# A Mamba block with a mixture-of-experts feed-forward on one core: the first sequence's opening in token halves, and the feed-forward's steps ahead of the projections

## The chip, the cores and the metric

One core of one Trainium2 chip runs the kernel. The metric is the device time of the program in microseconds (us). The core has a matmul engine (TensorE, PE in the rows; its weight loads are the row PEld), a vector engine (VectorE, DVE), an activation engine (ScalarE, ACT), a general engine (GpSimd, POOL) and a sync engine (SyncE, SP) that here only issues DMAs. SBUF is the working memory, PSUM the eight banks that TensorE writes. All data is float32. A float32 matmul shows in the trace as two MATMUL records.

## The reference, cut to what matters

Four sequences of 512 tokens, 128 features each. The layer is a selective state-space (Mamba) block, then a feed-forward layer, both with a residual:

```python
x = x + mamba(layernorm(x))
x = x + ffn(layernorm(x))

# mamba: E = 256 inner channels, N = 16 states, K = 4 taps, R = 8
xn = layernorm(x) * ln_g + ln_b
u, z = split(xn @ W_in)
u2 = silu(causal_conv(u, conv_w) + conv_b)            # 4 taps along the tokens
dt_lo, B, C = split(u2 @ W_xp)                         # 8, 16 and 16 columns
dt = softplus(dt_lo @ W_dt + b_dt)
h[t] = exp(dt[t] * A) * h[t-1] + dt[t] * u2[t] * B[t]  # for each channel and state
y[t] = sum over states of h[t] * C[t], plus D * u2[t]
out = x + res_scale * ((y * silu(z)) @ W_out)
# ffn: silu(x@sw1)*(x@sw3)@sw2, plus two experts of eight for each token (a fixed hash), gelu
```

## The kernel before, in words

**Units.** The recurrence is the bulk of the work. Its 4 sequences x 16 steps are 64 units. In the first three sequences a unit is one half of the channels (128) by two states by 512 tokens; the last sequence is cut in token halves, with four states a unit. For a unit g:

- ScalarE writes two rows of decays, exp(dt x A), into a ring of five PSUM banks called `decay` (`decay_row`, L555, or L560 and L563 in the last sequence).
- GpSimd multiplies `wdt` (dt x u2) by the broadcast rows of B into `drive`, two units ahead of use (`unit`, L449).
- VectorE runs two scans over the tokens (L995; L1000 with a carried state) and multiplies the result by the rows of C into `hc` (L1027, L1032). In units 1, 5, 10 and 13 of each sequence GpSimd does that multiply, into `hcp` (L462).
- TensorE adds the products of all states in the bank `yacc` by matmuls with the identity (`accumulate`, L790), and D x u2 by a diagonal matrix (L784). It adds the unit before, so it stands behind VectorE.

After eight units a channel half is complete and VectorE multiplies `yacc` by silu(z) into `yg` (steps y0 and y1, L1093). TensorE's first `accumulate` of the next half waits for that. For unit 0 the rows of B and C come from TensorE (row0 to row3, L869); for all others the rows `small` go to a scratch in DRAM (L396, step bc_out of SP) and come back broadcast to 128 partitions in 16 DMAs of 512 KB (`bcbc`, L376).

**The order of the work** is written out by hand. Each engine has a list FIRST, then for each unit what EARLY, PROJ (the projections of the next sequence), FFN (the feed-forward of the sequence before) and TAIL name for it, then LAST; the generator `order` puts them in a row, and each engine runs its row strictly in this order. In a unit the steps of PROJ come before those of FFN. PROJ's number is counted from the start of the sequence before the one that is projected, FFN's from the start of the one after.

**The opening (FIRST, sequence 0).** SP loads x in two DMAs of 64 partitions for each sequence, and `w_in`. ScalarE's queue first loads the convolution taps, broadcast to 128 partitions (`taps`, a view of `yg`, 512 KB, L519), then four small vectors. VectorE takes the statistics of x (ln1, L962 to L1043), GpSimd raises to the power -0.5 (fac1, L479), VectorE normalises (xn, L1061), TensorE transposes (tr1, L831), ScalarE copies to `xnT` with the gain and bias (L652). The taps are folded in the weights on VectorE (w_conv, L1047, four instructions), so that the convolution and the projection are four shifted matmuls for each half of the channels (u0a to u1b, L843, 512 tokens each). ScalarE applies silu (L570). TensorE makes the 40 rows dt_lo, B, C (xd, L858), ScalarE copies them to `small` (L685), TensorE makes dt (L864), ScalarE applies softplus (L584), VectorE makes `wdt` (L323) and the first `drive` (L1080). Between them VectorE prepares sequences 1 to 3 (three times ln1 and three times xn). `warm` are matmuls without use (L812).

**Banks.** Two PSUM banks (`bank`) form a ring for all matmul results that another engine reads. `take` waits until the use before last of the ring has been read (the semaphore `freed`, raised by the reader), so the order of the steps also says which step waits for which reader. In steps s0, s1, g0, g1 (L897) g0 takes the bank of s0 and waits for ScalarE's silu of it (L707).

**The feed-forward** of a sequence, by TensorE's steps: wo (output projection, L877), VectorE adds the residual (L1102) and takes statistics, GpSimd fac2, ScalarE xn2 (L695), then tr2 (transposes, L890) and ScalarE's copy to `xT` (L700), s and g (L897, read by L707 and L732), GpSimd's product hs (L502), the experts eu (L916, gelu L741), fo0 (L923) which needs hs, fo1 and fo2 (L932), bt (transposes back, L940) and VectorE's `res` (L1126).

## Time and profile before

| | us |
|---|---|
| three timed runs: lowest, median, highest | 284.12, 284.46, 286.36 |
| the profiled execution, its own time | 286.05 |
| its span, first to last instruction | 284.3 |
| busy: TensorE, weight loads | 247.5 (87%), 143.2 |
| busy: VectorE | 242.8 (85%) |
| busy: GpSimd | 221.6 (78%) |
| busy: ScalarE | 203.6 (72%) |

The busy shares are means over stages with different limits. "Idle before" and the name behind "<-" say how long an engine stood before an instruction, and which one ended that. The TensorE clock is given as the share of full speed that was granted: 1.00 is 2.4 GHz, 0.50 is 1.2 GHz. The chain of waits is followed backwards from the last instruction to whatever released each one.

### The profile page before, as it was taken

Reading aid. Unit: us, or ns where it says so; the run is one execution under the profiler, and the core shown is the slowest. Engines: PE = TensorE matmul, PEld = TensorE weight load, DVE = VectorE, ACT = ScalarE, POOL = GpSimd, SP = SyncE. Lnnn points to the kernel's source line nnn. Section 1 sums busy time; section 2 is a strip of 40 time slices with the busy share of each in tenths; the row PEclk is TensorE's granted clock in tenths of the full one; section 3 lists DMA queues with packets and bytes.
Section 4 is the critical chain, followed back from the end, with each engine's and each line's share of the span. In section 5 each row is a group of like instructions: output and inputs, shape, how many; then the busy total and the mean of one; then the engine's idle time right before and its main releaser. Section 6 shows DMA issues by size and latency. Waiting matters only on the chain.

```text
span 284.3 us, 3187 instructions
## 1 busy us (share of the span) xinstructions
PE 247.5 (87%) x900; PEld 143.2 (50%) x900; DVE 242.8 (85%) x345; ACT 203.6 (72%) x355; POOL 221.6 (78%) x136
## 2 busy tenths in 40 slices
PE   1799699999999998499999989589997678798984
PEld 1545244447464453144554534235495356586873
DVE  2864999969999999998899789999799999899621
ACT  1306678898878666997978819999984897769142
POOL 4152699978999989798999897799949999974020
PEclk9989889999999999869999999999999999999999
DMA  7841999145989000367493001658760100001001
GB/s 184 191 121 44 326 393 387 52 128 167 266 281 335 7 1 9 129 213 279 143 301 120 0 12 37 223 202 314 212 235 11 26 0 1 3 0 37 2 1 37
DMA packets 25519, 38.58 MB, mean 136 GB/s; under 512 B 1743, under 2 KB 8708, under 8 KB 25501
## 3 DMA queue, kind: packets, MB, share of 16 engines
q1 hardware_dynamic: 25104, 37.72, 41.3%
q10 hardware_dynamic: 300, 0.59, 0.8%
q8 instruction: 7, 0.11, 0.2%
q0 software_dynamic: 96, 0.07, 0.1%
q14 instruction: 12, 0.09, 0.1%
HBM read 37.06 MB, written 1.31 MB: 135 GB/s over the span
## 4 chain that ended last, share of the span: by engine, by line
PE 55%; DVE 22%; ACT 8%; issue 8%; DMA 3%; POOL 2%; SPq 0%; DVEq 0%; ACTq 0%; POOLq 0%
PE yacc L790 26%; PE bank L843 11%; DVE decay L995 9%; PE yacc L806 2%; DVE h_sb L995 2%; PE yacc L784 2%; PE bank L897 2%; DMA xin<-in_L_attn_x_dram 2%; DVE h_sb L1000 2%; ACT decay L563 1%; DVE stat L962 1%; ACT decay L555 1%; PE bank L923 1%; PE bank L858 1%; PE bank L877 1%
## 5 line engine op out<-in xcount | busy, mean ns | idle before, releaser
L449 POOL TENSOR_TENSOR drive<-wdt,bcbc 128x1024 f32<-128x1024 f32 x63 | 147.4, 2361 | 19.7 <-DMA bcbc<-bc_scratch 11.3
L995 DVE TENSOR_TENSOR_SCAN decay<-decay,drive 128x512 f32<-128x512 f32 x82 | 95.8, 1212 | 4.0 <-POOL drive L449 2.9
L790 PE MATMUL yacc<-hc,ident 128*128 128x512 f32 (+1 forms) x240 | 93.0, 519 | 4.3 <-DVE hc L1032 2.1
L555 ACT ACTIVATE decay<-dt,a_neg 128x512 f32<-128x512 f32 x96 | 62.0, 680 | 20.0 <-DVE hc L1027 10.3
L790 PEld LDWEIGHTS yacc<-hc,ident 128*128 128x128 f32 x240 | 44.6, 193 | 39.4 <-issue 28.9
L1027 DVE TENSOR_TENSOR hc<-decay,bcbc 128x1024 f32<-128x1024 f32 x37 | 45.3, 1224 | 1.1
L462 POOL TENSOR_TENSOR hcp<-h_sb,bcbc 128x1024 f32<-128x1024 f32 x16 | 37.8, 2362 | 4.7 <-DVE h_sb L995 2.5
L995 DVE TENSOR_TENSOR_SCAN h_sb<-decay,drive 128x512 f32<-128x512 f32 x28 | 32.7, 1206 | 0.9 <-ACT decay L555 0.9
L843 PE MATMUL bank<-xnT,w_conv 128*128 128x512 f32 x64 | 32.0, 650 | 1.7 <-DVE w_conv L1047 1.1
L563 ACT ACTIVATE decay<-dt,a_neg 128x255 f32<-128x255 f32 (+1 forms) x64 | 27.0, 460 | 5.3 <-DVE hc L1027 4.2
L790 PE MATMUL yacc<-hcp,ident 128*128 128x512 f32 (+1 forms) x80 | 30.3, 509 | 0.2 <-POOL hcp L462 0.2
L540 ACT ACT_TABLE_LOAD x18 | 23.1, 1283 | 1.4
L843 PEld LDWEIGHTS bank<-xnT,w_conv 128*128 128x128 f32 x64 | 13.0, 207 | 18.7 <-issue 18.5
L790 PEld LDWEIGHTS yacc<-hcp,ident 128*128 128x128 f32 x80 | 15.0, 190 | 13.2 <-issue 10.5
L1000 DVE TENSOR_TENSOR_SCAN decay<-decay,h_end,drive 128x256 f32<-128x256 f32 x24 | 16.0, 737 | 0.2 <-DVE res L1126 0.2
L589 ACT ACT_TABLE_LOAD x12 | 15.4, 1283 | 0.3
L897 PE MATMUL bank<-xT,w_s 128*128 128x512 f32 x24 | 11.6, 608 | 3.0 <-ACTq L711 2.8
L1032 DVE TENSOR_TENSOR hc<-decay,bcbc 128x512 f32<-128x512 f32 x20 | 12.9, 686 | 0.3
L479 POOL TENSOR_TENSOR both<-both,k_mhalf 128x4 f32<-128x4 f32 (+1 forms) x2 | 3.3, 1660 | 11.5 <-DVE inv L1043 11.5
L890 PE MATMUL bank<-ident,xn 128*128 128x128 f32 x16 | 3.2, 320 | 9.4 <-ACTq L586 7.2
L570 ACT ACTIVATE u<-bank,cols 128x512 f32<-128x512 f32 x8 | 5.5, 688 | 7.7 <-PE bank L843 7.4
L877 PE MATMUL bank<-w_out,yg 128*128 128x128 f32 x56 | 7.0, 277 | 3.0 <-ACTq L537 3.0
(136 smaller groups left out, 319.8 us busy)
## 6 DMA issues: line engine op xcount, KB each, us to landing
bcbc<-bc_scratch SPq DMA_DIRECT2D x64, 512.0 KB, 7.3
xin<-in_L_attn_x_dram SPq DMA_DIRECT2D x8, 128.0 KB, 4.8
w_e<-in_L_ffn_w_dram SPq DMA_DIRECT2D x2, 512.0 KB
out_dram<-res SPq DMA_DIRECT2D x6, 128.0 KB, 2.4
yg<-in_L_attn_conv_w_dram ACTq DMA_DIRECT2D x1, 512.0 KB, 4.5
w_s<-in_L_ffn_sw_dram SPq DMA_DIRECT2D x3, 128.0 KB
w_in<-in_L_attn_W_in_dram SPq DMA_DIRECT2D x1, 256.0 KB, 5.5
bc_scratch<-small SPq DMA_DIRECT2D x4, 64.0 KB, 1.6
```

What stands on the lines that cost most here:

```text
L449: nc.gpsimd.tensor_tensor(out=by_state(drive[:, g % DRIVES], states), in0=wdt[:, b % 2, hf, t0:t0 + size].unsqueeze(1).broadcast_to([128, ...
L462: nc.gpsimd.tensor_tensor(out=by_state(hcp, states), in0=by_state(h_sb, states), in1=rows(g, 1), op=ALU.mult).then_inc(hcp_ok, 1)
L540: nc.scalar.preload_act_table_set("exp_and_others")
L555: fn(kept(r), dt[:, b % 2, hf, :], ACT.Exp, scale=a_neg[:, hf, n:n + 1]).then_inc(decay_ok, 1)
L563: ins = fn(both_states[:, i, skip:], dt[:, b % 2, hf, t0 + skip:t0 + T // 2], ACT.Exp, scale=a_neg[:, hf, n:n + 1])
L589: nc.scalar.preload_act_table_set("silu_and_others")
L790: ins = mm(y, ident[:, :], by_state(product(g), states)[:, i], start=(first and i == 0), stop=(last and i == states - 1))
L843: ins = mm(m[:, :], w_conv[:, k, hf * 128:(hf + 1) * 128], xnT[:, b, k:k + T], start=(k == 0), stop=(k == TAPS - 1))
L897: mm(m[:, :], w[:, hf * 128:(hf + 1) * 128], xT[:, :], start=True, stop=True).then_inc(filled, 1)
L995: v.tensor_tensor_scan(hs_row[k], kept(r), drive[:, g % DRIVES, k], 0.0, ALU.mult, ALU.add).then_inc(scan_ok, 1)
L1000: ins = v.tensor_tensor_scan(hs_row[k][:, at], kept(r)[:, at], drive[:, g % DRIVES, k, at], h_end[:, hf, n:n + 1], ALU.mult, ALU.add)
L1027: v.tensor_tensor(out=by_state(product(g), states), in0=by_state(decay[:, at:at + 2], states), in1=rows(g, 1), op=ALU.mult).then_inc(hc_ok, 1)
```

## The change

Four things change.

1. **The opening of sequence 0 runs in two halves of 256 tokens**, A and B, from the transposes to dt: trA and trB, cA (both channel halves of A), cB0 and cB1 (B, one channel half each; cB1 writes the spare bank decay 0), xdA and xdB, dtA and dtB. VectorE, no longer ScalarE, copies the 40 rows to `small`, half by half, and makes `wdt` in halves. The semaphores xn_ok, xnT_ok and small_ok count one more. fac1 is one GpSimd instruction for each sequence (before, one for sequence 0 and one for the other three), and VectorE's order of ln1 and xn changes.
2. **The taps come by one row.** The 512 KB broadcast goes. A DMA of one partition (4 KB) behind the four vectors of ScalarE's queue brings them to `small`, which VectorE has cleared before. Two matmuls by a column of the identity spread them to all partitions in the banks decay 3 and 4, where VectorE reads them for w_conv. Six matmuls on the cleared `w_xp` (warm0) stand at the head of TensorE's list.
3. **In each unit the steps of FFN stand ahead of those of PROJ, on TensorE and ScalarE.** GpSimd's hs comes one unit later.
4. **The first gate y0 of sequence 0** stands in unit 9, between the scans and the multiply; before, it stood ahead of those scans.

```diff
-VIA_RING = (0, 2, 3)
+VIA_RING = (2, 3)
...
-    "POOL": {6: ["fac2"], 8: ["x1b"], 13: ["hs"]},
+    "POOL": {6: ["fac2"], 8: ["x1b"], 14: ["hs"]},
...
+def early_half(s):
+
+    at = T // 2 if "B" in s else 0
+    return slice(at, at + T // 2)
...
-        for c in range(SEQS):
-            at = u - N * (c - 1)
-            yield from ((s, 0 if c == 1 and s[0] == "z" else c) for s in PROJ[engine].get(at, [])
-                        if c >= 1 and (s, c) != ("u", 1))
+        ahead = []
+        for c in range(1, SEQS):
+            ahead += [(s, 0 if c == 1 and s[0] == "z" else c) for s in PROJ[engine].get(u - N * (c - 1), []) if (s, c) != ("u", 1)]
+        behind = []
         for c in range(SEQS - 1):
             if c < LATE - 1 or u < N * LATE:
-                yield from ((s, c) for s in FFN[engine].get(u - N * (c + 1), [])
-                            if c < LATE - 2 or s not in ("bt", "store"))
+                behind += [(s, c) for s in FFN[engine].get(u - N * (c + 1), [])
+                           if (c < LATE - 2 or s not in ("bt", "store")) and (s, c) != ("y0", 0)]
+        yield from behind + ahead if engine in ("PE", "ACT") else ahead + behind
...
-        taps = yg[:, :, :].rearrange("p h t -> p (h t)").rearrange("p (e k) -> p e k", k=TAPS)
...
+        tap_row = small[0:1, :, :].rearrange("o i t -> o (i t)")
...
+        tap_banks = decay[:, 3:5, :]
+        taps = tap_banks.rearrange("p b t -> p (b t)").rearrange("p (e k) -> p e k", k=TAPS)
...
-                    sp.wait_ge(small_ok, b + 1)
+                    sp.wait_ge(small_ok, b + 2)
...
-            pool.wait_ge(zero_ok, 1)
+            pool.wait_ge(zero_ok, 3)
...
-                    seqs = slice(0, 1) if b == 0 else slice(1, SEQS)
-                    pool.wait_ge(var1_ok, 2 * seqs.stop)
-                    tt(out=both[:, seqs, :], in0=both[:, seqs, :], in1=k_mhalf[:, seqs, :], op=ALU.pow).then_inc(fac1_ok, 1)
+                    pool.wait_ge(var1_ok, 2 * (b + 1))
+                    tt(out=both[:, b, :], in0=both[:, b, :], in1=k_mhalf[:, b, :], op=ALU.pow).then_inc(fac1_ok, 1)
...
-            act.dma_start(taps.rearrange("p e k -> p (e k)"),
-                          conv_w.rearrange("e k -> (e k)").partition_broadcast(128)).then_inc(in_w_in, 16)
...
+            act.wait_ge(zero_ok, 1)
+            act.dma_start(tap_row, conv_w.rearrange("(o e) k -> o (e k)", o=1)).then_inc(in_taps, 16)
...
+                elif s in ("trA", "trB"):
+                    m, k = full(s, b)
+                    at = early_half(s)
+                    fn(xnT[:, b, TAPS - 1 + at.start:TAPS - 1 + at.stop], m[:, at], ACT.Identity, scale=g_col, bias=b_col).then_inc(xnT_ok, 1)
...
+                elif s in ("dtA", "dtB"):
+                    m, k = full(s, b)
+                    ok, at = (dt_half_ok, dt_ok)[s == "dtB"], early_half(s)
+                    fn(dt[:, b, 0, at], m[:, at], ACT.Softplus, bias=dtb_col[:, 0:1]).then_inc(ok, 1)
...
+                elif s == "warm0":
+                    pe.wait_ge(zero_ok, 2)
+                    for i in range(b):
+                        mm(yacc[:, 0:128], w_xp[:, 0, :], w_xp[:, 0, :], start=True, stop=True)
...
+                elif s == "taps":
+                    pe.wait_ge(in_taps, 16)
+                    for i in range(2):
+                        ins = mm(tap_banks[:, i], ident[:, 0:1].broadcast_to([128, 128]), small[:, i, :], start=True, stop=True)
+                    ins.then_inc(taps_ok, 1)
...
+                elif s in ("cA", "cB0", "cB1"):
+                    m, at = take(s, b), early_half(s)
+                    pe.wait_ge(pad_ok, 1)
+                    pe.wait_ge(xnT_ok, 1 if s == "cA" else 2)
+                    for i, hf in enumerate(range(HALF) if s == "cA" else [int(s[-1])]):
+                        for k in range(TAPS):
+                            pe.wait_ge(conv_ok, k + 1)
+                            ins = mm(m[:, T // 2 * i:T // 2 * i + T // 2], w_conv[:, k, hf * 128:(hf + 1) * 128],
+                                     xnT[:, b, k + at.start:k + at.stop], start=(k == 0), stop=(k == TAPS - 1))
...
+                    if g == PAIRS + 1:
+                        gate("y0", 0)
...
+                    k = b
+                    dve.wait_ge(in_w_in, 16)
+                    dve.wait_ge(taps_ok, 1)
+                    v.tensor_tensor(out=w_conv[:, k, :], in0=w_in[:, 0:E], in1=taps[:, :, k], op=ALU.mult).then_inc(conv_ok, 1)
...
+                elif s in ("xdA", "xdB"):
+                    m, k = full(s, b)
+                    v.tensor_copy(small[0:ROWS, b, early_half(s)], m[0:ROWS, early_half(s)]).then_inc(small_ok, 1)
```

**VectorE in the opening.** The order of its instructions before, from the first normalisation to the first `wdt`:

```order
L1061 TENSOR_SCALAR hs1<-xin,mv1,both 128x128 x4
L1047 TENSOR_TENSOR w_conv<-w_in,yg 128x256 x4
...
L1057 TENSOR_SCALAR a_neg<-a_exp 128x32
L1061 TENSOR_SCALAR hs1<-xin,mv1,both 128x128 x4
L1061 TENSOR_SCALAR he<-xin,mv1,both 128x128 x8
L323 TENSOR_TENSOR wdt<-dt,u2 128x512
```

and now:

```order
L1136 TENSOR_SCALAR hs1<-xin,mv1,both 128x128 x2
L1123 TENSOR_TENSOR w_conv<-w_in,decay 128x256 x2
L1136 TENSOR_SCALAR hs1<-xin,mv1,both 128x128 x2
L1123 TENSOR_TENSOR w_conv<-w_in,decay 128x256 x2
...
L1132 TENSOR_SCALAR a_neg<-a_exp 128x32
L1136 TENSOR_SCALAR he<-xin,mv1,both 128x128 x4
L1141 COPY small<-bank1 40x256
L1141 COPY small<-bank0 40x256
L1148 TENSOR_TENSOR wdt<-dt,u2 128x256 x2
```

The copies of xdA and xdB stand behind the normalisation of sequence 3; before, VectorE had nothing to do between that and `wdt`.

**TensorE in unit 24.** (tr2 of sequence 0 is L890, now L951; dt0 and dt1 of sequence 2 are L864, now L925; then the sums of the next unit.) Before:

```order
L790 MATMUL yacc<-hc,ident 128x512 x2
L864 MATMUL bank0<-small,w_dt 128x512
L864 MATMUL bank1<-small,w_dt 128x512
L890 MATMUL bank0<-ident,xn2 128x128 x4
L790 MATMUL yacc<-hc,ident 128x512 x2
```

and now:

```order
L818 MATMUL yacc<-hc,ident 128x512 x2
L951 MATMUL bank1<-ident,xn2 128x128 x4
L925 MATMUL bank0<-small,w_dt 128x512
L925 MATMUL bank1<-small,w_dt 128x512
L818 MATMUL yacc<-hc,ident 128x512 x2
```

The transposes moved ahead of the two projections, and no longer take the bank that dt0 has filled. ScalarE's copy to `xT` moved likewise ahead of its softplus.

**GpSimd around unit 30.** Before, hs (L502, now L511) stood ahead of `hcp` (L462, now L472) and of the drive of unit 32 (L449, now L459):

```order
L502 TENSOR_TENSOR hs1<-xn2,hs1 128x512
L502 TENSOR_TENSOR hs1<-misc,hs1 128x512
L462 TENSOR_TENSOR hcp<-h_sb,bcbc 128x1024
L449 TENSOR_TENSOR drive<-wdt,bcbc 128x1024 x4
```

and now:

```order
L472 TENSOR_TENSOR hcp<-h_sb,bcbc 128x1024
L459 TENSOR_TENSOR drive<-wdt,bcbc 128x1024
L511 TENSOR_TENSOR hs1<-xn2,hs1 128x512
L511 TENSOR_TENSOR hs1<-misc,hs1 128x512
L459 TENSOR_TENSOR drive<-wdt,bcbc 128x1024 x3
```

One `hcp` and one drive moved ahead of the two products.

## Rows read from the trace of the kernel before

**Rows 1.** The page: its line of the chain that ended last, by engine.

```profile
PE 55%; DVE 22%; ACT 8%; issue 8%; DMA 3%; POOL 2%; SPq 0%; DVEq 0%; ACTq 0%; POOLq 0%
```

**Rows 2.** The page's DMA issues: KB each, us to landing.

```profile
yg<-in_L_attn_conv_w_dram ACTq DMA_DIRECT2D x1, 512.0 KB, 4.5
```

**Rows 3.** Stretches: busy PE, PEld, DVE, ACT, POOL, then granted clock, DMA share, GB/s.

```profile
2.00:6.00 4.00, 0.00 (x0) 0.00 (x0) 0.49 (x1) 1.28 (x1) 2.40 (x11) 1.00 1.03 243
...
14.00:16.00 2.00, 2.00 (x3) 0.67 (x2) 1.93 (x17) 0.00 (x0) 0.00 (x0) 0.50 1.11 329
```

**Rows 4.** The timeline of the opening: start us, us, engine, line, idle before.

```profile
6.97 0.87 DVE L962 BATCH_NORM_STATS2 stat<-xin 128x6 f32<-128x128 f32 x4 [4.49 <-DMA xin<-in_L_attn_x_dram]
...
9.56 1.11 DVE L1061 TENSOR_SCALAR hs<-xin,mv,both 128x128 f32<-128x128 f32 x4 [1.17 <-POOL both L479]
...
10.59 2.20 DVE L1047 TENSOR_TENSOR w_conv<-w_in,yg 128x256 f32<-128x256 f32 x4
...
17.01 0.17 DVE L1057 TENSOR_SCALAR a_neg<-a_exp 128x32 f32<-128x32 f32 x1
...
24.12 0.59 ACT L685 ACTIVATE small<-bank 40x512 f32<-40x512 f32 x1 [0.75 <-PE bank L858]
...
30.73 6.97 POOL L449 TENSOR_TENSOR drive<-wdt,bcbc 128x1024 f32<-128x1024 f32 x3 [7.63 <-DMA bcbc<-bc_scratch]
...
33.06 0.81 DVE L1067 TENSOR_SCALAR xnT<-yacc,cols 128x512 f32<-128x512 f32 x1 [0.22 <-DVE hc L1015]
```

**Rows 5.** The chain of waits, in order of time: start us, us, what.

```profile
12.46 8.82 PE bank L843 x16
...
24.86 1.11 PE bank L864 x2
25.99 0.70 ACT dt L584
...
39.24 5.15 PE bank L843 x12
...
101.83 1.80 PE bank L877 x16
```

**Rows 6.** The timeline around unit 9: VectorE's first gate.

```profile
61.67 0.69 DVE L1093 TENSOR_TENSOR yg<-yacc,gz 128x512 f32<-128x512 f32 x1 [2.14 <-PE yacc L790]
```

**Rows 7.** Who waited for whom, VectorE, 104 to 166 us: total, times, longest.

```profile
DVE x L1102 <- PE bank L877: 2.3, 1, 2.3
DVE decay L995 <- POOL drive L449: 1.4, 1, 1.4
DVE h_sb L995 <- ACT decay L555: 0.9, 1, 0.9
```

**Rows 8.** The timeline around TensorE's tr2 in units 24 and 40.

```profile
116.42 1.63 ACT L695 ACTIVATE xn<-x,shift,inv 128x128 f32<-128x128 f32 x4
...
121.33 1.11 PE L890 MATMUL bank<-ident,xn 128*128 128x128 f32 x4 [4.30 <-ACTq L586]
...
122.24 3.62 PE L790 MATMUL yacc<-hc,ident 128*128 128x512 f32 x4
...
129.41 0.69 ACT L707 ACTIVATE hs<-bank,cols 128x512 f32<-128x512 f32 x1 [1.41 <-PE bank L897]
...
181.47 0.66 PE L890 MATMUL bank<-ident,xn 128*128 128x128 f32 x4 [2.90 <-ACTq L586]
```

**Rows 9.** Stretches in those two units, columns as in rows 3.

```profile
120.00:121.00 1.00, 0.00 (x0) 0.00 (x0) 1.00 (x2) 0.99 (x2) 1.00 (x1) 0.50 0.98 272
...
179.00:181.00 2.00, 0.00 (x0) 0.00 (x0) 1.97 (x3) 1.97 (x3) 0.28 (x2) 1.00 0.97 305
```

**Rows 10.** The timeline: hs, fo0, which reads it, and the wait in unit 48.

```profile
135.48 1.27 POOL L502 TENSOR_TENSOR hs<-xn,hs 128x512 f32<-128x512 f32 x1 [1.71 <-ACT xn L732]
...
142.39 1.88 PE L923 MATMUL bank<-hs,w_s 128*128 128x512 f32 x4
...
201.93 2.35 DVE L995 TENSOR_TENSOR_SCAN decay<-decay,drive 128x512 f32<-128x512 f32 x2 [1.44 <-POOL drive L449]
```

130 lines of the change are left out of this document (84 added, 46 removed), and 6 rows, old and new, of the table FIRST.

## The prediction

> **What bounds the kernel now.** I read first the page's chain, then the timeline of the opening, then the waits by stretch. The chain [rows 1] is 55% TensorE and 22% VectorE, so what counts is where it changes hands. There are three stretches.
>
> Until 33.9 us it is one sequence's latency. x arrives at 6.97, and the convolution cannot start before 12.46 [rows 4, 5]. The eight matmuls of 512 tokens show as 16 records and take 8.82 us; at full clock twelve such records take 5.15 [rows 5], 0.43 each, so 16 would take 6.9. The other 1.9 us is half clock: 0.50 granted from 14 to 16 [rows 3]. The rows are complete in `small` at 24.12 + 0.59 = 24.7. From there two things leave: SP's round trip through DRAM, behind which GpSimd's first drive starts at 30.73, and dt, scan 0 and the copy of sequence 1, which ends at 33.06 + 0.81 = 33.9 [rows 4].
>
> From 34 to 103.6 TensorE has a queue of work: the chain stays on it up to the output projection of sequence 0 at 101.83 to 103.6 [rows 5]. VectorE waited for it once, 2.14 us at the first gate [rows 6].
>
> After that VectorE leads with short waits: in 104 to 166 us 2.3 for TensorE's output projection of sequence 1, 1.4 for a drive, 0.9 for a decay [rows 7], and once more 1.44 for a drive at 201.93 [rows 10].
>
> **When x arrives.** The broadcast of the taps moves 512 KB [rows 2] in the stretch in which x is loaded, at 243 GB/s and a DMA share of 1.03 from 2 to 6 us [rows 3]. x of sequence 0 is itself 256 KB and lands only at 6.97. Without 512 KB ahead of or beside it, at that rate, it lands 2.1 us earlier: 4.9. Bounds: nothing (if x waits for its own queue), and 2.9 (then x would land at about 4.1, where the taps would bind, below). I take 2.1, since the engines were full and all that was full before x landed moves up.
>
> The Trainium skill says otherwise (DMA: Bandwidth & Descriptors, Queues, rings and completion order): each DMA engine takes the queues in turn, packet by packet. By that rule x was delayed by its equal share only, 256 KB, and the gain is about 1.0 us. No row here tells whose packets went first; it is the third rival.
>
> **The taps.** Two matmuls of 512 columns are four records, 1.7 us at full clock, 3.4 at half. They wait for a one-row DMA behind four small ones and for the clearing of `small`. The broadcast itself took 4.5 from issue to landing [rows 2]; a small one behind a shorter queue should land at about 5.2. With one record at half speed and three at full, and the three warm matmuls, VectorE gets the taps at 7.5 to 8.5, and wants them at 8.1. I charge 0.4, bounds 0 and 1.5. Reading them from PSUM instead of SBUF I cost at nothing: the instruction count and shapes of w_conv are the same.
>
> **The opening, two lines.** VectorE: statistics and power take 9.56 - 6.97 = 2.6, so 7.5. Two normalisations 0.55, two w_conv 1.1, again 0.55 and 1.1 [rows 4]: 10.8. w_xp and three ln1 take 17.01 - 12.79 = 4.2, three xn 3 x 1.11 = 3.3 [rows 4], a_neg and seams 0.2: 18.5, with the taps' 0.4, 18.9. Only then does it copy xdA and xdB, 0.4 each (half of ScalarE's 0.59 and a fixed part): `small` is complete at 19.7.
> TensorE: trB after the second pair of normalisations at 9.7, with 0.4 for it 10.1. The convolution is again 6.9 at full clock, now without a gap: 17.0. xdA 0.9, then the silu of cB1 has passed beside it, xdB 0.9 (four records of 0.43 in all, as many as the whole xd had): 18.8. So VectorE's own preparation of the other sequences is what comes late next, by 0.1 us, and it covers only 0.1 of half clock. The copies add to VectorE what ScalarE gave up.
> `small` at 19.7 against 24.7 is 5.0 earlier, and the drives of GpSimd with it. From there to the end of the copy of sequence 1 it was 33.9 - 24.7 = 9.2 us. Half of dt (1.11), of softplus (0.70) and of the `wdt` behind it (as long again) now runs before, beside the other half: 1.2, less 0.2 of fixed parts. So the copy ends at 19.7 + 8.2 = 27.9 instead of 33.9. **First term: -6.0 us** for TensorE's queue. VectorE's unit 1 then waits for the drive, which gains 5.0 and had been ready 0.7 before VectorE was, and gains 5.7. That queue starts 6.0 earlier and holds the same work, so 6.0 arrive at 103.6. fac1 in four pieces costs nothing: each follows its ln1 beside VectorE's next ln1.
>
> **The first gate.** VectorE does the two scans of unit 9 (2.35 us by a like pair [rows 10]) in its 2.14 us wait [rows 6], and the gate comes 0.2 later than before. TensorE has dt0 and dt1 to do there, so nobody waits. It gives VectorE 2.0 us ahead of TensorE's queue, which is what arrives last at 103.6. **Second term: 0**, and it covers the 0.3 us by which VectorE's start gains less. If TensorE's queue ran dry (its sums wait for products), it would be worth up to 2.0 only where the first term failed.
>
> **FFN's steps first.** In unit 24 tr2 waited behind dt0 and dt1, for the bank that ScalarE's softplus frees, 4.30 us [rows 8]. Now it waits for xn2 alone, done at 116.42 + 1.63 = 118.05. The four transposes go at 118.1 and not 121.33, 3.2 earlier, then dt0 and dt1 follow, 1.7 us of which 0.5 more is a bank, so the next sums start 1.4 earlier. Their clock: the granted clock had fallen to 0.50 by 120 in the gap of 4.30, and four records took 3.62 where 0.43 each make 1.7 [rows 8, 9]; in unit 40 the gap was 2.90 and the clock stayed at 1.00 [rows 8, 9]. Now the gap is 2.9, so I take full clock, 1.8 us and more gained. That makes over 3 us, but TensorE does not keep them: g0 needs the bank of s0, and ScalarE's silu cannot run before 128.0 (it then stood 1.41 for s0, until 129.41 [rows 8]). So g0, g1 and all behind them gain 1.4. Then hs: it ended at 135.48 + 2 x 1.27 = 138.0; one hcp and one drive of 6.97 / 3 = 2.3 each [rows 4] go ahead of it, 1.71 of that in what was GpSimd's wait [rows 10], so it ends at about 141.0. fo0 was at 142.39 [rows 10] and arrives at 141.0. No loss, and VectorE's 1.4 and 0.9 [rows 7] go. What remains is TensorE, 1.4 earlier, at the output projection of sequence 1, where VectorE waited 2.3. **Third term: -1.4.** Bounds: 0 if hs is later than TensorE by so much, and -4.2 if ScalarE does not hold g0 (3.2 of gap and 2.3 of clock, less 1.3 for the banks).
>
> The Trainium skill (TensorE: Matmul & The Clock Gate, Part 1) holds that throttled is the default and that activity releases it. The trace agrees (0.50 after a gap of 4.30, 1.00 after 2.90), and by the rule the six matmuls of warm0 and the three behind the taps help only as far as they close the gaps; the sum is the same.
>
> In the next round VectorE leads. Only the drive of unit 48 counts, 1.44 us [rows 10]: GpSimd now makes it before hs (2.5), so the wait goes. fo0 then stands behind hs by 0.6, and the output projection of sequence 2 has 0.3 too little cover. **Fourth term: -1.1**, bounds -1.4 and 0. bt ahead of xd puts the rows of the next sequence 0.4 later, and z0 behind VectorE's `res`, where GpSimd and TensorE have idle time. From there on all orders are those of before, and I carry the sum to the end.
>
> **Sum.** -6.0 - 1.4 - 1.1 = -8.5 us. The profiled execution, 286.05 with a span of 284.3, would be 277.5, its span 275.8. That execution lay 1.6 above the median of the runs shown, so against 284.46 I forecast 276.0. Its own range is 273.5 to 278.5.
>
> **Rivals.**
> *ScalarE does not hold the middle* (0.12). For it: TensorE loses 4.30 and its clock there. Against: the chain of banks. The third term is -4.2: 273.2.
> *The reordering gives nothing back* (0.12): TensorE waits for hs in both rounds, since two pieces of 2.3 on GpSimd go ahead of it, and uses up what tr2 won. For it: in GpSimd's row nothing else moves. Only the first term is left: 278.5.
> *x comes less early* (0.20), 1.0 or 0 instead of 2.1. For it: x's own queue of small pieces. 277.1 or 278.1.
> *Given back* (0.06): the chain is earlier up to 103.6, but another engine or the loads of `bcbc`, whose first drive is bound by DMA [rows 4], then take all but 1 or 2 us: 283.
> *Slower* (0.04): TensorE stays at half clock from the taps to dt. Taps 3.4, convolution 16 x 0.86 = 13.8, xd 3.4: `small` is complete at 28.5 and not 24.7, and with the gap in unit 24 as cold as before, nothing comes back: 288.3. It decides once 5.1 us of half-clock loss have gathered, 12 of 16 records. For it: 0.50 in 14 to 16 [rows 3] after a gap of 2 us with few transposes. Against: TensorE is busy from about 2 us on.
>
> **Chances.** The forecast has 0.46. The range 272.5 to 280.5 holds it and the first three rivals with most of their spread. Measurement can tell about 1%, 2.8 us. Faster by over 1% (under 281.6): 0.90; within 1%: 0.06; slower: 0.04.
>
> **What would show it.** Right: x at about 4.9 and w_conv at 8.0 to 8.6; `small` complete near 19.7, with VectorE busy without a gap until the first copy; granted clock 1.00 in the convolution; the copy of sequence 1 done near 28; no wait at the first gate; tr2 of unit 24 straight after xn2 at full clock; g0 held by ScalarE; no wait for drives in units 32 and 48. Wrong: x at 6 or later; TensorE's second step later than VectorE's last xn, or half clock there; a gap in TensorE before 98; hs as the releaser of fo0 for more than 1 us.

## The result and the profile after

The changed kernel takes 280.72 us (median of 4 runs, 280.22 to 282.22); the kernel before, run beside it, 285.41 (4 runs, 284.12 to 288.99). The ratio is 0.9866, 95% interval 0.9821 to 0.9911: 1.3% faster. In two further comparisons it was 280.68 against 286.12 (0.9818, 0.9763 to 0.9873) and 281.13 against 284.95 (0.9879, 0.9841 to 0.9917). The ratios leave out executions more than 1.5% above the fastest of their kernel, so they differ from the ratios of the medians. The profiled executions went from 286.05 (span 284.3) to 280.34 (span 278.5), 5.7 us. The forecast was 276.0, its range 272.5 to 280.5: the direction was right, and the time lies 4.7 above the forecast and just above the range.

VectorE in the opening after (start us, us, engine line, form, idle before; answers to [rows 4]):

```profile
5.20 0.87 DVE L1023 BATCH_NORM_STATS2 stat<-xin 128x6 f32<-128x128 f32 x4 [2.72 <-DMA xin<-in_L_attn_x_dram]
...
8.31 0.75 DVE L1123 TENSOR_TENSOR w_conv<-w_in,decay 128x256 f32<-128x256 f32 x2
...
18.01 0.42 DVE L1141 COPY small<-bank 40x256 f32<-40x256 f32 x1
18.87 0.41 DVE L1141 COPY small<-bank 40x256 f32<-40x256 f32 x1 [0.45 <-PE bank L909]
...
22.85 2.34 DVE L1068 TENSOR_TENSOR_SCAN hc<-decay,drive 128x512 f32<-128x512 f32 x2 [0.22 <-ACT decay L564]
...
26.73 0.81 DVE L1154 TENSOR_SCALAR xnT<-yacc,cols 128x512 f32<-128x512 f32 x1 [0.22 <-DVE hc L1090]
```

TensorE in the opening after, the taps and the convolution, same columns:

```profile
5.42 2.54 PE L883 MATMUL decay<-small,ident 128*128 128x512 f32 x4
...
9.97 5.41 PE L898 MATMUL bank<-xnT,w_conv 128*128 128x256 f32 x24
15.22 1.89 PE L898 MATMUL decay<-xnT,w_conv 128*128 128x256 f32 x8
```

The stretch of 13 to 16 us (columns as in [rows 3], where the granted clock was 0.50 from 14 to 16):

```profile
13.00:16.00 3.00, 3.00 (x16) 2.63 (x15) 2.97 (x19) 1.31 (x3) 1.39 (x2) 1.00 1.01 285
```

x is there at 5.20 and not 6.97, the convolution runs from 9.97 to 17.1 without a gap at full clock, and `small` is complete at 19.28 instead of 24.71. The first scan starts 6.3 us earlier (29.18 before), the copy of sequence 1 ends at 27.5 instead of 33.9.

From here on, jobs 0 to 2 are the feed-forwards of sequences 0 to 2, and jobs 3 and 4 those of the two token halves of sequence 3. A dip is a stretch in which TensorE's granted clock falls to 0.50.

TensorE in the middle after: output projection of job 0, unit 24 (transposes first), g0 (second L958), unit 38:

```profile
95.01 1.95 PE L938 MATMUL bank<-w_out,yg 128*128 128x128 f32 x16
...
111.21 0.63 PE L951 MATMUL bank<-ident,xn 128*128 128x128 f32 x4 [2.92 <-ACT xn L723]
111.67 3.27 PE L925 MATMUL bank<-small,w_dt 128*128 128x512 f32 x4
...
121.72 1.99 PE L958 MATMUL bank<-xT,w_s 128*128 128x512 f32 x4 [0.28 <-ACTq L739]
...
162.11 1.98 PE L878 MATMUL bank<-xnT,w_in 128*128 128x512 f32 x4 [2.56 <-DVEq L1206]
```

The last of these, a wait of 2.56 us for the bank that VectorE's residual of job 0 frees, is new. VectorE: the first gate, the addition of job 1, the gate in unit 48, the addition of job 2:

```profile
55.49 0.67 DVE L1039 TENSOR_TENSOR yg<-yacc,gz 128x512 f32<-128x512 f32 x1
...
155.71 0.75 DVE L1178 SCALAR_TENSOR_TENSOR x<-bank,rs_col,xin 128x512 f32<-128x512 f32 x1 [2.47 <-PE bank L938]
...
196.66 0.69 DVE L1039 TENSOR_TENSOR yg<-yacc,gz 128x512 f32<-128x512 f32 x1 [0.92 <-PE yacc L818]
...
203.19 0.74 DVE L1178 SCALAR_TENSOR_TENSOR x<-bank,rs_col,xin 128x512 f32<-128x512 f32 x1
```

The addition of job 2 stood at 212.14 before: 8.95 us are gained there, more than the forecast's whole sum. The tail gives 3.2 of them back. TensorE in the tail after:

```profile
234.29 1.21 PE L938 MATMUL bank<-w_out,yg 128*128 128x128 f32 x8 [3.00 <-ACTq L546]
235.57 3.52 PE L984 MATMUL bank<-hs,w_s 128*128 128x512 f32 x4
...
265.80 1.87 PE L964 MATMUL bank<-xT,w_s 128*128 128x256 f32 x4 [0.57 <-ACT xT L728]
267.46 1.92 PE L964 MATMUL decay<-xT,w_s 128*128 128x256 f32 x4
```

VectorE there, with its waits for TensorE in brackets:

```profile
246.52 0.42 DVE L1039 TENSOR_TENSOR yg<-yacc,gz 128x256 f32<-128x256 f32 x1 [1.82 <-PE yacc L818]
...
269.41 0.88 DVE L1189 SCALAR_TENSOR_TENSOR hs<-decay,cols,hs 128x256 f32<-128x256 f32 x2 [4.74 <-PE decay L964]
...
275.28 0.42 DVE L1202 SCALAR_TENSOR_TENSOR res<-bank,x1b 128x256 f32<-128x256 f32 x1 [3.41 <-PE bank L1001]
```

The two stretches behind those TensorE rows, columns as above, granted clock 0.50:

```profile
236.00:238.00 2.00, 2.00 (x3) 0.74 (x3) 1.82 (x7) 1.99 (x5) 1.11 (x3) 0.50 0.00 0
267.00:269.00 2.00, 2.00 (x6) 1.61 (x5) 0.00 (x0) 1.18 (x3) 0.00 (x0) 0.50 0.00 0
```

The same four matmuls (L984) took 1.98 before, behind the same wait of 3.00, and the two groups of L964 1.10 and 1.03. VectorE's gate and its last `hs` wait for them. Ahead of the second dip stand only two short waits of TensorE, 0.69 and 0.57 us, and the kernel before has both too. The last residual was at 281.00, so 5.72 remain.

**Stage lengths.** Most readings below are one table, read from the starts in the profiles: first scan, output projection of job 0, then the time to the next start: projections of jobs 1, 2, 3 and 4, and the last residual. Columns *to 3*, *to 4* and *to end* are the tail.

```
run                 scan 0  proj. 0   to 1   to 2   to 3   to 4  to end
before               29.18   101.67  60.53  46.20  34.83  24.32  13.45
before_again         27.04    98.98  59.99  46.20  34.83  26.01  13.45
tail_fill_before     27.13    99.07  60.58  46.21  34.81  24.32  13.32
order_only           27.29    99.24  59.02  47.94  34.29  26.84  15.12
opening_only         23.36    96.08  60.55  46.41  34.61  26.83  15.11
after                22.85    95.01  58.71  46.25  34.32  25.86  15.13
again                22.97    95.34  58.64  46.24  34.29  26.01  15.13
again_2              23.09    95.54  58.66  46.25  34.31  26.01  15.12
gate_back            23.04    95.75  58.66  46.25  34.29  25.92  15.13
hs13                 22.58    94.58  58.66  47.94  34.83  24.31  13.45
taps_load_back       25.33    97.68  58.66  46.24  34.30  24.33  13.44
no_overlap           25.48    97.81  58.66  46.23  34.29  26.01  15.12
order_2440           23.10    95.24  58.93  46.20  35.99  26.02  15.12
tail_fill            23.28    95.83  58.95  47.94  34.30  24.33  13.32
fill_2440            23.02    95.07  58.86  46.20  34.30  24.32  13.33
all_fill             22.92    94.96  58.86  46.24  34.30  24.32  13.32
all_fill_2           23.04    95.23  58.86  46.24  35.99  24.32  13.32
```

From *to 2* on a stage has one length, or that length and 1.5 to 1.7 us more (46.2 or 47.9, 34.3 or 36.0, 24.3 or 26.0, 13.4 or 15.1; twice 26.8, where the half clock lasted twice as long). The 0.5 between 34.8 and 34.3 is something else, see *hs13*, and in *opening_only* 0.2 of it lies in the stage ahead. In each of these longer stages the profile shows TensorE at half clock while VectorE comes to wait for it. Not every dip makes a stage longer: *after* has one in *to 1* and one in *to 3* that cost under 0.1 us.

### The profile page after: what moved, and what is told of

The parts are those of the page before. It is cut to its first block, busy times and chain, and to the rows that moved or that the text cites. A ratio compares the mean times of both kernels' runs of the same rounds, so it can differ in the third digit from the quotient of the medians.

```text
span 278.5 us, 3236 instructions
## 1 busy us (share of the span) xinstructions
PE 249.3 (90%) x914; PEld 147.6 (53%) x914; DVE 243.0 (87%) x348; ACT 203.6 (73%) x358; POOL 222.4 (80%) x138
## 4 chain that ended last, share of the span: by engine, by line
PE 56%; DVE 16%; ACT 14%; issue 7%; POOL 5%; DMA 1%; SPq 0%; DVEq 0%; ACTq 0%
PE yacc L818 26%; PE bank L871 7%; DVE decay L1068 5%; ACT decay L572 3%; ACT decay L564 3%; POOL drive L459 2%; PE yacc L834 2%; DVE h_sb L1068 2%; PE bank L898 2%; PE bank L984 2%; DVE h_sb L1073 2%; PE bank L925 2%; PE bank L878 2%; PE yacc L812 2%; ACT he L769 2%
## 5 line engine op out<-in xcount | busy, mean ns | idle before, releaser
L459 POOL TENSOR_TENSOR drive<-wdt,bcbc 128x1024 f32<-128x1024 f32 x63 | 147.6, 2371 | 12.5 <-DVE decay L1068 5.9
L818 PEld LDWEIGHTS yacc<-hc,ident 128*128 128x128 f32 x240 | 45.3, 195 | 40.7 <-issue 31.5
L472 POOL TENSOR_TENSOR hcp<-h_sb,bcbc 128x1024 f32<-128x1024 f32 x16 | 37.9, 2368 | 8.3 <-DVE h_sb L1068 4.0
L871 PE MATMUL bank<-xnT,w_conv 128*128 128x512 f32 x48 | 21.7, 594 | 0.6 <-DVE xnT L1154 0.6
L871 PEld LDWEIGHTS bank<-xnT,w_conv 128*128 128x128 f32 x48 | 8.9, 189 | 11.9 <-issue 11.5
L958 PE MATMUL bank<-xT,w_s 128*128 128x512 f32 x24 | 12.2, 634 | 2.7 <-ACTq L739 2.7
L1039 DVE TENSOR_TENSOR yg<-yacc,gz 128x512 f32<-128x512 f32 (+1 forms) x10 | 5.8, 581 | 6.1 <-PE yacc L818 6.1
L878 PE MATMUL bank<-xnT,w_in 128*128 128x512 f32 x16 | 8.1, 618 | 3.2 <-DVEq L1206 2.6
L925 PE MATMUL bank<-small,w_dt 128*128 128x512 f32 x14 | 8.4, 699 | 1.8 <-DVE hc L1090 1.6
L488 POOL TENSOR_TENSOR both<-both,k_mhalf 128x4 f32<-128x4 f32 x4 | 4.2, 1040 | 7.3 <-DVE inv L1118 7.3
```

The costliest lines, as they stand in the source:

```text
L459: nc.gpsimd.tensor_tensor(out=by_state(drive[:, g % DRIVES], states), in0=wdt[:, b % 2, hf, t0:t0 + size].unsqueeze(1).broadcast_to([128, ...
L472: nc.gpsimd.tensor_tensor(out=by_state(hcp, states), in0=by_state(h_sb, states), in1=rows(g, 1), op=ALU.mult).then_inc(hcp_ok, 1)
L818: ins = mm(y, ident[:, :], by_state(product(g), states)[:, i], start=(first and i == 0), stop=(last and i == states - 1))
L871: ins = mm(m[:, :], w_conv[:, k, hf * 128:(hf + 1) * 128], xnT[:, b, k:k + T], start=(k == 0), stop=(k == TAPS - 1))
L925: mm(m[:, :], w_dt[:, hf * 128:(hf + 1) * 128], small[:, b % 2], start=True, stop=True).then_inc(filled, 1)
```

## The experiments

**The two kernels again.** *again* and *again_2* are the changed kernel, *before_again* the kernel before, unaltered.

> The changed kernel once more, unaltered. Theory A (the half clock in the tail belongs to this kernel: TensorE waits 3.00 us ahead of the output projection of job 3 and falls to half clock behind it): the dips at about 235 to 239 and 266 to 270 stand again within 1 us, and the lead over the kernel before falls again from 8.9 us at the addition of job 3 to 5.5 to 6 us at the end; median 280 to 281.5. Theory B (where a dip comes is not fixed by the kernel): at least one of the two is missing or elsewhere, and the span is up to 3 us shorter, 275.5 to 277.

> The kernel before once more, unaltered, for where its TensorE clock falls. Theory A (dips belong to the kernel and its waits): as in its first profile, none behind the 3.00 us wait at 240 to 243, and the tail from the output projection of job 2 to the last residual takes 72.5 us again (it is 75.3 and 75.4 us in two executions of the changed kernel). Theory B (behind a wait of that length the clock falls in most executions of either kernel, and the first profile of the kernel before happened to be one without): a dip behind the 3.00 us wait and one in the last chain here too, the tail 75 to 76 us.

> The changed kernel a third time. Theory A (a wait of 3 us in the tail lets the clock fall in most executions, not in all): the tail from the output projection of job 2 to the last residual is either 72.0 (no dip), 73.7 (one) or 75.4 us (two), and its whole time is 280 to 281.5 as median, with single runs from 277 to 283. Theory B (the dips are fixed by the change): 75.3 to 75.5 us again, as in both executions profiled so far.

Medians: 280.68 (6 runs), 286.78 (4 runs, 282.82 to 289.3) and 281.13 (6 runs). All three profiled executions of the changed kernel have both dips of the tail (*to 4* 25.9 to 26.0, *to end* 15.1), so on these three the theory that the dips belong to it held, and nothing shows the "most, not all" of *again_2*. But the kernel before can have the first one too. VectorE's first statistics in *before_again*, which wait for x:

```profile
6.52 0.87 DVE L962 BATCH_NORM_STATS2 stat<-xin 128x6 f32<-128x128 f32 x4 [4.04 <-DMA xin<-in_L_attn_x_dram]
```

TensorE there, convolution and projection of job 3:

```profile
12.01 7.11 PE L843 MATMUL bank<-xnT,w_conv 128*128 128x512 f32 x16 [1.07 <-DVE w_conv L1047]
...
240.00 1.16 PE L877 MATMUL bank<-w_out,yg 128*128 128x128 f32 x8 [2.99 <-ACTq L537]
```

Its VectorE at the gate behind them, which waited 0.34 in the first profile:

```profile
252.38 0.42 DVE L1093 TENSOR_TENSOR yg<-yacc,gz 128x256 f32<-128x256 f32 x1 [2.03 <-PE yacc L790]
```

Its granted clock behind the wait:

```profile
242.00:244.00 2.00, 2.00 (x4) 0.88 (x3) 1.97 (x7) 1.99 (x5) 1.76 (x5) 0.50 0.02 4
```

Its tail took 74.3, between the two theories' 72.5 and 75 to 76. The opening matters as much: x was there at 6.52, not 6.97 as in [rows 4], the convolution took 7.11, not 8.82 as in [rows 5], and the projection of job 0 came at 98.98, not 101.67. Two other kernels with the opening of before agree (99.07, 99.24). So the opening that the forecast was made against was the slow one of four.

**The tail's waits filled.** In the changed kernel (*tail_fill*) and in the kernel before (*tail_fill_before*); `hot` and `PAD` are matmuls of zeros, added where TensorE would wait, on sums that are open or on the bank that the next step takes.

```diff
-    "PE": {1: [("wo", 2)], 2: [("hot", 8), ("bt", 1)], 4: [("tr2", 2)], 5: [("s0", 2), ("s1", 2)], 6: [("g0", 2), ("g1", 2)],
-           8: [("eu0", 2), ("eu1", 2)], 9: [("wo", 3)], 10: [("fo0", 2)], 11: [("fo1", 2), ("fo2", 2)], 12: [("tr2", 3)],
-           13: [("bt", 2), ("sh", 3)], 14: [("eh", 3), ("gh", 3)]},
+    "PE": {1: [("wo", 2)], 2: [("hot", 8), ("bt", 1)], 3: [("hot", 5)], 4: [("tr2", 2)], 5: [("s0", 2), ("s1", 2)], 6: [("g0", 2), ("g1", 2)],
+           8: [("eu0", 2), ("eu1", 2)], 9: [("hot", 14), ("wo", 3)], 10: [("fo0", 2)], 11: [("fo1", 2), ("fo2", 2)], 12: [("tr2", 3)],
+           13: [("bt", 2), ("sh", 3)], 14: [("eh", 3), ("gh", 3), ("hot", 6)]},
+PAD = {('tr2', 2): 7, ('tr2', 4): 3, ('sh', 4): 2}
+                    for i in range(PAD.get((s, b), 0)):
+                        mm(m[:, 0:128], zeros[:, :], ident[:, :], start=True, stop=True)
```

> The changed kernel with matmuls of zeros in TensorE's waits from unit 51 on (5, 7, 14, 6, 3 and 2 of them). Theory A: no second of the stretch 230 to 272 is under full clock, the second wait of the last chain shrinks back to that of the kernel before, and the time is 2.0 to 3.1 us under the changed kernel (277.6 to 278.7 against 280.7). Theory B: the added matmuls do nothing, within 0.6 us of the changed kernel, or 0.5 us slower where they delay work behind them.

> The same added matmuls in the kernel before, whose tail has full clock already. Both theories: within 0.6 us of the kernel before (284.5 to 286). If it is faster by over 1 us, the tail of the kernel before does lose to half clock in most executions, and its one profiled execution hid that; then the comparison of the two tails has to be told differently.

*tail_fill*: 278.20 (6 runs), 2.5 under *again* in the same comparison; ratio to before 0.9724 (0.9667 to 0.9782). Its TensorE around the projection of job 3:

```profile
233.87 3.29 PE L835 MATMUL yacc<-ident,zeros 128*128 128x128 f32 x28
237.02 1.16 PE L939 MATMUL bank<-w_out,yg 128*128 128x128 f32 x8
238.30 1.98 PE L989 MATMUL bank<-hs,w_s 128*128 128x512 f32 x4
```

Its VectorE at the gate:

```profile
247.72 0.42 DVE L1044 TENSOR_TENSOR yg<-yacc,gz 128x256 f32<-128x256 f32 x1 [0.33 <-PE yacc L819]
```

Its granted clock in the two stretches:

```profile
237.00:240.00 3.00, 2.89 (x14) 1.84 (x13) 2.00 (x7) 2.92 (x7) 2.28 (x3) 1.00 0.01 3
267.00:269.00 2.00, 2.00 (x12) 1.79 (x12) 0.12 (x1) 0.88 (x3) 0.00 (x0) 1.00 0.01 4
```

The wait is full of zeros, the four matmuls of L989 (L984 of the changed kernel) take 1.98 again, and VectorE's gate waits 0.33 and not 1.82: theory A. The run fills the places ahead of both dips at once, so it does not show whether the second would go with the first alone. The tail is 71.95 us, 3.4 less than after. *tail_fill_before*: 284.15 (12 runs) against 286.12, ratio 0.9968 (0.9928 to 1.0007). The medians say 2 us, the ratio says no difference that is sure; with *before_again* it fits a tail of before that loses in some executions.

**The opening alone.** The unit orders, `hs` and the first gate as in the kernel before, in the changed kernel's opening (the generator in the form that it had; the first two lines here show its effect and are not its text).

```diff
-        yield from behind + ahead if engine in ("PE", "ACT") else ahead + behind
+        yield from ahead + behind
-    "POOL": {6: ["fac2"], 8: ["x1b"], 14: ["hs"]},
+    "POOL": {6: ["fac2"], 8: ["x1b"], 13: ["hs"]},
-                    if g == PAIRS + 1:
-                        gate("y0", 0)
```

> The opening of the changed kernel (halves, taps by TensorE, smaller loads ahead) with the unit orders, the place of GpSimd's hidden product (unit 13) and the first gate (unit 8) as before. Theory of the prediction: the opening gives 6.0 to 6.7 us at the first output projection (95.2 to 95.8 in place of 101.8), and the orders' 2.3 us do not come: the third addition (job 2) is 6.1 to 6.8 us earlier than before (205.3 to 206 in place of 212.1). Rival (the gain at unit 24 comes from the earlier opening alone, since the projections' clock and waits shift with it): 203 to 204. At the end, 1.5 to 3 us less of it if the tail's clock falls here too: 279 to 282.

281.95 (6 runs, 278.6 to 284.85). The projection of job 0 stands at 96.08; that is 5.6 earlier than in the first profile of before, 2.9 to 3.2 than in the three others. The stage *to 1* is 60.55, as before: the gain of the middle does not come with the opening alone. Its addition of job 2 was at 206.58, just past the 205.3 to 206 of the theory and far from the rival's 203 to 204. In the whole time the orders' gain is not shown: the median lies 1.3 over that of *again* in the same comparison, but the single runs overlap, and the ratio to before, 0.9765 (0.9690 to 0.9840), is no higher than the 0.9818 of *again*.

**The orders alone** (*order_only*), in the kernel before:

> The kernel before with the new unit orders alone (the FFN's steps ahead of the projections on TensorE and ScalarE, the hidden product in unit 14; first gate at its old place, opening as before). Theory of the prediction: nothing at the first output projection (101.7), -1.4 us at the second (160.8 in place of 162.2), -2.5 at the third (205.9 in place of 208.4), if the clock is full behind the transposes of unit 24; nothing of it if the dip at the transposes stays and g0 is held. As measured in the changed kernel against the opening alone: -1.8 to -2.1 at the second and -2.0 to -3.0 at the third. Rival (the orders give only because the opening shifted the waits): under 0.5 us at both. Median 1.5 to 2.8 us under the kernel before by the first, within 1 us by the rival.

287.09 (12 runs) against 287.49; ratio 1.0084 (1.0042 to 1.0127), so by the ratio 0.8% slower. The stage *to 1* shrank by 1.0 to 1.6, about as expected, and the whole time did not. It is lost behind a row that the kernel before does not have, where the clock fell:

```profile
166.64 2.55 PE L851 MATMUL bank<-xnT,w_in 128*128 128x512 f32 x4 [2.56 <-DVEq L1131]
```

*to 2* is 47.94 in place of 46.20, and the tail has both dips. So neither the theory's time nor the rival's reason was right: the orders give about 1.3 in the middle and bring a wait at which the clock may take 1.7.

**hs in unit 13** (`14: ["hs"]` back to `13: ["hs"]`):

> The changed kernel with GpSimd's hidden product back in unit 13; the FFN's steps stay ahead. Theory of the prediction (third and fourth term are two things: TensorE's earlier steps of unit 24 give the middle, the later hs only takes the drives' waits away): the stretch from the output projection of job 0 to that of job 1 stays at 58.7 us within 0.4, since TensorE is what VectorE waits for there, and the drives' waits of 1.4 in unit 32 and 1.44 in unit 48 come back, the second of which costs 0.5. Rival (the place of hs makes the middle's gain): that stretch goes back to 60.0 to 60.5 us, and the median is 1.3 to 1.8 us over the changed kernel.

282.15 (12 runs, 278.81 to 284.72; the profiled execution is the fastest of them). *to 1* is 58.66: the middle's gain comes with the order on TensorE and ScalarE, not with the place of hs. The drives' waits are back, and *to 3* is 34.83 as before instead of 34.30:

```profile
133.66 2.35 DVE L1068 TENSOR_TENSOR_SCAN decay<-decay,drive 128x512 f32<-128x512 f32 x2 [1.00 <-POOL drive L459]
...
194.71 2.35 DVE L1068 TENSOR_TENSOR_SCAN decay<-decay,drive 128x512 f32<-128x512 f32 x2 [1.45 <-POOL drive L459]
```

**The first gate back in unit 8** (*gate_back*, the two lines `if g == PAIRS + 1` / `gate("y0", 0)` out, y0 again in the generator):

> The changed kernel with the first gate back ahead of unit 8's scans. Theory of the prediction (the gate's place is worth nothing, since the wait goes with it and VectorE waits either way for the same sums): first output projection within 0.3 us of the changed kernel's 95.0 to 95.3. Rival (it saved the 2.14 us that VectorE waited there less the 0.8 that it waits in unit 9): first output projection 1.0 to 1.4 us later, 96.2 to 96.7, median 281.7 to 282.3.

282.24 (6 runs). Its gate waits 2.05 us for TensorE again, and from the first scan to the projection of job 0 it takes 72.7 us, against 72.4 in *again* and *again_2*, which have the same dip at 28 to 32 us; *opening_only*, with that dip and the gate at its old place, takes 72.7 too. The gate's place is worth 0.3. The projection, 95.75, is near the theory and not near the rival's 96.2 to 96.7; the median lies in the rival's 281.7 to 282.3, but no changed kernel ran in the same comparison.

**The load of the taps back** (*taps_load_back*):

```diff
+            act.dma_start(yg[:, :, :].rearrange("p h t -> p (h t)"),
+                          conv_w.rearrange("e k -> (e k)").partition_broadcast(128)).then_inc(in_big, 16)
             for i, vec in enumerate((ln_g, ln_b, conv_b, b_dt)):
...
+                        dve.wait_ge(in_big, 16)
                         gate("y0", 0)
```

> The changed kernel, in which ScalarE's queue starts again with the broadcast of the taps (512 KB, into a tile that nothing reads). Theory of the prediction: x of sequence 0 lands about 2 us later than the 5.20 of the changed kernel (7.0 to 7.3), and all of the opening with it; first scan 24.7 to 25.1 instead of 22.9, median 282 to 283. Rival (queues in turn, packet by packet): x lands 1.0 us later (6.2), first scan 23.9. Rival (the loads hardly share an engine, x came early since DVE's or other small work moved): under 0.4 us later.

282.61 (6 runs). VectorE, first statistics and first w_conv:

```profile
7.01 0.87 DVE L1025 BATCH_NORM_STATS2 stat<-xin 128x6 f32<-128x128 f32 x4 [4.53 <-DMA xin<-in_L_attn_x_dram]
...
10.79 0.75 DVE L1126 TENSOR_TENSOR w_conv<-w_in,decay 128x256 f32<-128x256 f32 x2 [0.58 <-PE decay L885]
```

TensorE's spreading of the taps:

```profile
7.26 3.40 PE L885 MATMUL decay<-small,ident 128*128 128x512 f32 x4 [0.48 <-DMA small<-in_L_attn_conv_w_dram]
```

x is 1.8 later (7.01 against 5.20), and VectorE waits another 0.6 for the taps: their row, queued behind the broadcast, lets TensorE start at 7.26 and not 5.42, and its four records take 3.40 and not 2.54. That makes 2.2 to 2.5 us at the first scan. By this pair the first theory held and the rule of queues in turn (6.2) did not, but the time of x varies from one execution to the next: 6.28 to 7.01 in the five profiles with the broadcast (*before*, *before_again*, *order_only*, *tail_fill_before* and this one; mean 6.65), 4.84 to 5.63 in the twelve without (mean 5.2). The means are 1.4 apart, between the 1.0 of the rule and the 2.1 of the theory. Nor is the wait for the taps the load's alone: *opening_only*, without the load, has 0.57 of it, where those four records took 3.27.

**The halves in series** (*no_overlap*):

```diff
-                    pe.wait_ge(xnT_ok, 1 if s == "cA" else 2)
+                    pe.wait_ge(xnT_ok, 2)
-                            pe.wait_ge(u2_ok, 1 if s == "xdA" else 2)
+                            pe.wait_ge(u2_ok, 2)
-                    pe.wait_ge(small_ok, 1 if s == "dtA" else 2)
+                    pe.wait_ge(small_ok, 2)
```

> The changed kernel with the halves in series: the convolution of half A waits for the transposes' copy of half B too, the projection xdA for the silu of both halves of B, and dtA for both copies into small. No step is added; what is gone is that half B runs beside half A's next step. Theory (the halves' overlap makes about half of the opening's gain): the convolution starts 0.9 us later (11.0 in place of 10.0 to 10.1), small is complete 1.5 us later (20.9 in place of 19.4), and the first scan, whose dtB now also stands behind the copies, 1.9 us later (24.8 to 24.9 in place of 22.9). Rival (VectorE's preparation of the other sequences holds the copies anyway, so the overlap is worth little): small complete under 0.6 us later and the first scan under 1 us.

283.42 (10 runs). TensorE's convolution:

```profile
10.85 5.42 PE L898 MATMUL bank<-xnT,w_conv 128*128 128x256 f32 x24 [0.86 <-ACT xnT L672]
```

VectorE's first copy and first scan:

```profile
19.79 0.42 DVE L1141 COPY small<-bank 40x256 f32<-40x256 f32 x1 [2.07 <-PE bank L909]
...
25.48 2.34 DVE L1068 TENSOR_TENSOR_SCAN hc<-decay,drive 128x512 f32<-128x512 f32 x2 [0.22 <-DVE drive L1165]
```

`small` is complete at 21.08 (1.8 later, 1.5 expected), the first scan starts 2.4 to 2.6 later (1.9 expected). The overlap is worth about as much as the taps' load. The two together are more than the opening's whole gain against a clean opening of before, I suppose because halves in series have more pieces than the whole steps had; no run tells.

**Fewer swaps, and all waits filled.** *order_2440* has the FFN first in units 24 and 40 only (`... in ("PE", "ACT") and u in (24, 40)`). *all_fill* is *tail_fill* with 8 `warm` ahead of the transposes of sequence 1, 16 zeros ahead of those of unit 24 and `38: [("hot", 12)]`; *fill_2440* joins the two, without unit 38.

> The changed kernel with the FFN's steps ahead only in units 24 and 40 (the transposes); in units 32, 37 and 38 TensorE's order is that of before (sequence 3's projection ahead of job 0's last transposes). Theory: the wait of 2.56 us ahead of unit 38's gate projections, which is new with the full reordering, goes back to two short ones (0.3 and 1.1), the gain of the middle stays (58.7 us), and the stretch from the output projection of job 1 to that of job 2 is never 47.9 us (as in two of six executions that had the new wait) but 46.2 to 46.4; median 0.2 to 0.8 us under the changed kernel. Rival: the bank order is indifferent, as VectorE covers it: within 0.3 us and the same dips.

> That order with matmuls of zeros in the tail's waits, ahead of the transposes of sequence 1 and of those of unit 24, and none in unit 38. Theory: full clock from 20 us to the end, as with all waits filled, and the same time within 0.4 us (277.1 to 277.9). Rival: the wait of 2.90 us ahead of unit 40's transposes, filled by nothing, now draws a dip of 1.7 us in some executions: 278 to 279.

> The changed kernel with matmuls of zeros in the tail's waits as in the run before and also ahead of the transposes of sequence 1 (8), ahead of those of unit 24 (16) and ahead of the gate projections of unit 38 (12). Theory A (every fall of TensorE's clock comes behind a wait of 1.6 to 3 us, and a filled wait has none): no second under full clock from 20 to 275 us; against the run with the tail alone filled 0.5 to 2 us less (276.2 to 277.7), most of it at the output projection of job 1. Theory B (only the tail's dips reach the end, since VectorE sets the pace between): the dips go and the time is within 0.4 us of the run with the tail alone filled. Rival: the added matmuls of unit 24 delay the transposes by up to 0.3 us and dips come elsewhere, no gain.

> The changed kernel with all waits filled, a second time and beside the changed kernel. Theory A: no second under full clock from 20 us on, tail 71.9 to 72.0 us, span 275 to 276, median 277 to 278, which is 2.5 to 3.5 us under the changed kernel. Theory B: the first execution was a lucky one; the gain beside the changed kernel is under 1.5 us.

*order_2440*: 279.44 (6 runs, 277.89 to 282.61), ratio 0.9832 (0.9783 to 0.9881). The wait of 2.56 is gone (0.29 and 1.15 in its place), *to 1* and *to 2* are 58.93 and 46.20, but three stages of the tail have a dip in its profile: not told apart from the changed kernel. *fill_2440*: 278.58 (277.13 to 279.87), full clock from 20 to 272 in its profile; the profiled execution was the fastest, and the median lies in the rival's 278 to 279, so dips in other executions are not ruled out. *all_fill*: 277.51, full clock from 20 to 272, ratio 0.9704 (0.9637 to 0.9771). *all_fill_2*, beside *again_2*: 278.50 against 281.13, ratios 0.9779 (0.9746 to 0.9813) and 0.9879 (0.9841 to 0.9917). So there is a version better than both kernels, by 2.6 us under the changed one; *tail_fill* had given 2.5 in its own comparison. The expectation "no second under full clock" failed in *all_fill_2*: one wait that I had left bare, ahead of g0 of job 2, drew a dip; the median, 278.50, is above the 277 to 278 of theory A, the gain beside the changed kernel within its 2.5 to 3.5. TensorE there:

```profile
220.52 3.59 PE L962 MATMUL bank<-xT,w_s 128*128 128x512 f32 x4 [2.01 <-ACTq L741]
```

VectorE at the gate behind it, which waited 0.45 in *all_fill*:

```profile
229.85 0.42 DVE L1045 TENSOR_TENSOR yg<-yacc,gz 128x256 f32<-128x256 f32 x1 [2.14 <-PE yacc L820]
```

## Why the prediction was right in direction and wrong in size

The sum was -8.5 and the profiled pair shows -5.7: 2.8 too much. Another 1.6 came from the base: I took the profiled execution of before for 1.6 above its kernel and subtracted that from the changed kernel too. In the 16 or 17 runs beside the experiments the median of before was 284.95 to 287.49, so 286.05 was an ordinary execution and the 284.46 of three runs a low estimate. The changed kernel's own profiled execution lay 0.4 under its median; the three parts make the miss of 4.7. Up to the addition of job 2 the pair had gained 8.95 us, more than the sum; what is missing was lost behind it.

**The first term (-6.0, measured -6.7 in the pair, about -3.8 against three other executions).** Its steps held in the main: x at 5.20 (4.9 forecast; the bandwidth argument gave 2.1 us, the runs show 1.8 in one pair and 1.4 between the means), taps late by 0 to 0.6 (0.4 charged), w_conv at 8.31, `small` complete at 19.28 (19.7), the copy of sequence 1 at 27.5 (27.9). VectorE's last normalisation ended at 17.9, so it was TensorE, by 0.45 us, and not VectorE that came last. What did not hold is what it was subtracted from: [rows 5] has 1.7 us of half clock in the convolution, and x came 0.45 to 0.7 later, which the three other executions with this opening do not have. A third part, 0.5 us, was lost behind another dip at 33 to 38 us, between the first scan and the projection of job 0 (72.5 us there, 71.9 in the three others). The mechanism was right; the size was read from one execution, and that -6.0 and -6.7 lie close is luck.

By the Trainium skill (DMA: Bandwidth & Descriptors, Queues, rings and completion order) each DMA engine takes its queues in turn, packet by packet, from which I had worked out an estimate of 1.0 us for x. The runs show 1.8 in one pair and 1.4 between the means, with 0.7 to 0.8 us between executions on either side: more than the rule's 1.0, less than my 2.1, and where the two differ the measurement decides.

**The second term (0, measured -0.3).** VectorE did the two scans of unit 9 in its old wait; *gate_back* puts the wait and 0.3 us back.

**The third term (-1.4, measured -1.8 in the pair, -1.0 to -1.9 over all).** tr2 goes straight behind xn2, g0 is held by ScalarE, and the gain at the projection of job 1 is that of the order on TensorE and ScalarE alone: 60.0 to 60.6 with the old order, 58.6 to 59.0 with the new one, whatever the opening, hs or gate. I had taken full clock behind the gap of 2.9; it fell here all the same (3.27 for four records of dt) and not in *again*, and the stage is 58.7 and 58.6: ScalarE's bank hides it, as the banks were said to.

**The fourth term (-1.1, measured -0.5).** The drive's wait of 1.44 is gone, *to 3* falls from 34.83 to 34.30, and *hs13* puts back both. Where VectorE no longer waits for the drive it waits 0.92 for TensorE at the gate behind those scans. What I had put at 0.3 there was 0.9, and 1.44 less 0.92 is the 0.5.

**The step that failed: "From there on all orders are those of before, and I carry the sum to the end."** The orders are the same and the times are not. The wait of 3.00 us ahead of the projection of job 3 stands in both traces; behind it the clock fell in the changed kernel, and again in the last chain, 1.54 and 1.68 us. *tail_fill* takes both dips out by filling the waits and nothing else, which shows the cause: its tail is 3.4 us shorter, its median 2.5 lower. I had weighed half clock only for the opening and unit 24. The rival "given back" had the right shape, at the wrong place (loads and engines in the middle), and 283 was too much. By the Trainium skill (TensorE: Matmul & The Clock Gate, Part 1) throttled is the default and activity releases it, and the trace agrees: filled, the stretch has 1.00. But of the twelve profiles with an unfilled tail nine show the dip of *to 4* and three do not (*before*, *hs13*, *taps_load_back*), with the same waits: the clock may fall at such a wait, it need not.

A second step was priced at nothing and was not: bt ahead of xd in unit 37 makes the gate projections of unit 38 wait 2.56 us for VectorE's residual. In six of the nine profiles with that wait it was free; in *order_only*, *hs13* and *tail_fill* the clock fell behind it and took 1.7.

**The rivals.** "ScalarE does not hold the middle" is out (the stage does not follow the clock), "the reordering gives nothing back" too (*opening_only*: 60.55), "x comes less early" is not settled (1.8 us in one pair, 1.4 between the means, 2.1 forecast), and "slower" is out by the convolution at full clock in every profile of the new opening.

**What the change is worth.** By stages, without the slow opening of the first profile and without the tail's dips: opening 3.8, middle 1.0 to 1.9, the stage *to 3* 0.5, together 5.3 to 6.2 us. Of this only the opening's part is shown in the whole time; the orders' part is seen in the stages alone (*opening_only*, *order_only*). The three profiled executions of the changed kernel pay 3.3 to 3.4 us for dips in the tail, the two of the kernel before 0 and 1.7. That would leave 3 to 4; the medians show 3.8, 4.7 and 5.4, so the kernel before loses more in some executions than its two profiles show. The mean granted clock of the executions goes with it: of 70 recorded ones of the kernel before, 30 had 0.970 or less and took 287.1 to 292.8 us, the other 40 took 282.5 to 287.8; its two profiles have 0.974 and 0.988. Of the changed kernel's 16, two had so low a clock, and all took 279.4 to 283.0. In which stages the kernel before loses it was not seen.

What stays open: why the two dips stand in all three executions of the changed kernel and not in *hs13* or *taps_load_back*. The waits are equal to 0.1 us; no run here tells what decides. Those two are single executions and among the fastest of their kernels (278.81 of 278.8 to 284.7, 279.71 of 278.1 to 284.2), so they are no sign that these kernels keep their clock.

## What to carry to other kernels

Read TensorE's clock on both sides of each long wait before a gain is carried past it: a wait that was free in one profile may cost a fixed amount in the next, and a change upstream can turn it on. Where TensorE waits 2 to 3 us and someone waits for it soon after, matmuls of zeros into open sums or into the bank of the next step hold the clock; here that gave 2.5 us. And take the base of a sum from more than one execution, stage by stage, since one slow stage in the only profile is counted as gain.

## What the runs showed of the hardware that was not expected

Where VectorE waits for TensorE soon after, a fall of the clock costs its path nearly the same each time, 1.5 to 1.7 us in four different stages (2.5 in the two profiles where it lasted twice as long). In unit 24 it cost nothing (*to 1* is 58.71 with it, 58.64 without), nor behind the wait of 1.56 (*to 3* is 34.32 and 34.29). The same wait of 3.00 us, ahead of the same matmuls, was followed by full clock in three profiles and by half clock in nine; waits of 1.56 and 2.01 us (ahead of the transposes and of g0 of job 2) by half clock in two profiles each and by full clock in the others. With the wait filled by 14 matmuls of 128 columns it was full in five of five.
